# Eps inside the moments, X added by TensorE, and all weight halves made by GpSimd in a two-layer kernel

## The diff under test

1. The moments' tile gets a third group of statistics (count 0, mean 0, squares 128 * 1e-5), so that the variance has eps in it; the squares of the expert part run over a 129th column that holds the other eps, with the scale 1/128 in the activation. The separate VectorE operations for eps go.
2. TensorE adds X: identity times X opens the accumulation (PX), the projection closes it (P2). Moments and centring read the sum in PSUM; ScalarE copies it to X.
3. Both halves are centred ahead of the first modulation in layer 2 as well.
4. GpSimd makes all eight high halves, and the first low rest no longer waits for the first maxima.
5. The products with zeros become tasks (WARM) at the same places and counts; only the count ahead of the expert part goes from 26 to 21. The other tasks keep their order.

```diff
 def moments(nc, steps, stats, mv, source, blocks):
     for t in blocks:
-        last = nc.vector.bn_stats(stats[:, t, :], source(t))
+        last = nc.vector.bn_stats(stats[:, t, 0:6], source(t))
     steps.then(last)
     for t in blocks:
         last = nc.vector.bn_aggr(mv[:, t, :], stats[:, t, :])
-    steps.then(last)
+    return last
...
-    def ask(self, variance, eps):
-        self.nc.vector.tensor_scalar(variance, variance, eps, None, ALU.add).then_inc(self.var_ready, 1)
+    def ask(self, variance):
+        variance.then_inc(self.var_ready, 1)
...
+        if kind == "PX":
+            wait_all(pe, w["x_biased"])
+            for t in att.blocks(*k):
+                pe.wait_ge(sem["p_ready"], self.sum_free(t))
+                nc.tensor.matmul(self.sums()[:, t, :], ident[:, :], sh["X"][:, t, :], start=True, stop=False)
         if kind == "P2":
+            self.slot("P1", *k).wait_read(pe)
+            wait_all(pe, w["out_ready"])
             for t in att.blocks(*k):
-                last = nc.tensor.matmul(bank[:, t * D:(t + 1) * D], hT[:, t * P:(t + 1) * P], w["wo"][:, :],
-                                        start=True, stop=True)
+                last = nc.tensor.matmul(self.sums()[:, t, :], hT[:, t * P:(t + 1) * P], w["wo"][:, :], start=False,
+                                        stop=True)
+            last.then_inc(sem["sum_ready"], 1)
...
-        if kind == "P2":
-            wait_all(dve, w["x_biased"])
-            nc.vector.tensor_tensor(sh["X"][:, part, :], sh["X"][:, part, :],
-                                    bank.rearrange("p (t d) -> p t d", t=TB)[:, part], ALU.add).then_inc(slot.read, 1)
...
-        keep(pe, idle, 26 * BANK)
+        keep(pe, idle, self.WARM[0] * BANK)
...
         for n, half in enumerate(HALVES):
+            act.wait_ge(sem["centred"], n + 1)
+            nc.scalar.activation(self.shared["X"][:, span(half), :],
+                                 w["sums"][:, span(half), :], ACT.Copy).then_inc(sem["x_kept"], 1)
...
-                last = nc.scalar.activation(self.gh[:, t, :], self.h[:, t, :], ACT.Square,
+                last = nc.scalar.activation(self.u[:, t, 0:D + 1], self.h_wide[:, t, :], ACT.Square, scale=D ** -0.5,
                                             accum_out=self.squares[:, t:t + 1])
...
-    T.15.2 PV.3.0 PV.3.1 PV.3.2 PV.3.3 W3L.2 OT.3.0 OT.3.1 W3L.3 P1.0 P1.1 P2.0 P2.1
+    T.15.2 PV.3.0 PV.3.1 PV.3.2 PV.3.3 W3L.2 OT.3.0 OT.3.1 W3L.3 PX.0 PX.1 P1.0 P1.1 P2.0 P2.1
...
             def high(pool, e):
-                pool.wait_ge(loaded["w12_second"], 32)
-                nc.gpsimd.tensor_copy(m["high"][:, :, cols], m["raw"][:, :, cols])
+                pool.wait_ge(loaded["w12_first" if e < EH else "w12_second"], 32)
+                nc.gpsimd.tensor_copy(m["high"][:, :, cols], m["raw"][:, :, cols]).then_inc(ready["high"], 1)
...
                 if kind == "LOW":
-                    if k[0] == 0:
-                        pool.wait_ge(A.sem["max_ready"], 1)
                     low(pool, *k)
...
             act = Once(act)
-            def high(act, e):
-                act.wait_ge(loaded["w12_first"], 32)
-                nc.scalar.activation(m["high"][:, :, cols], m["raw"][:, :, cols], ACT.Copy)\
-                    .then_inc(ready["high"], 1)
```

More of the change, by code:

```diff
@@ L215, with ask_elsewhere, wait_moments @@
 class Rstd:
+    EPS, SQUARES_EPS = 1e-5, 1e-6
     def __init__(self, nc, sem, name, power):
-        self.nc, self.power = nc, power
+        self.nc, self.power_tile = nc, power
         self.var_ready, self.rstd_ready = sem(f"{name}_var_ready"), sem(f"{name}_rstd_ready")
-        self.asked = self.given = 0
-    def ask(self, variance, eps):
+        self.asked = self.read = self.given = 0
+    def ask(self, variance):
         self.asked += 1
-        self.nc.vector.tensor_scalar(variance, variance, eps, None, ALU.add).then_inc(self.var_ready, 1)
+        self.read += 1
+        variance.then_inc(self.var_ready, 1)
         return self.asked
-    def ask_mean(self, total, scale, eps):
+    def ask_elsewhere(self):
         self.asked += 1
-        self.nc.vector.tensor_scalar(total, total, scale, eps, ALU.mult, ALU.add).then_inc(self.var_ready, 1)
         return self.asked
+    def wait_moments(self, dve):
+        dve.wait_ge(self.var_ready, self.read)
     def wait(self, dve, asked):
@@ L238, in gpsimd, with power, centre @@
         pool.wait_ge(self.var_ready, self.given)
-        self.nc.gpsimd.tensor_tensor(out, variance, self.power[:, 0:variance.shape[-1]], ALU.pow)\
-            .then_inc(self.rstd_ready, 1)
-def centre(nc, steps, out, source, mv, mods, blocks):
+        self.power(out, variance)
+    def power(self, out, variance):
+        self.nc.gpsimd.tensor_tensor(out, variance, self.power_tile[:, 0:variance.shape[-1]], ALU.pow)            .then_inc(self.rstd_ready, 1)
+def centre(nc, out, source, mv, mods, blocks):
     for t in blocks:
-        last = nc.vector.scalar_tensor_tensor(out[:, t, :], source[:, t, :], mv[:, t, 0:1], mods[:, 1, :],
+        last = nc.vector.scalar_tensor_tensor(out[:, t, :], source[t], mv[:, t, 0:1], mods[:, 1, :],
                                               ALU.subtract, ALU.mult)
-    return steps.done(last)
+    return last
 def shift(nc, out, rstd, mods, blocks):
@@ L336, in __init__ @@
         name = att.name
-        self.stats = sb(f"{name}_stats", [P, TB, 6])
+        self.stats = shared["stats"]
         self.mv = sb(f"{name}_mv", [P, TB, 2])
@@ L365, in transposed_bank, with sums, sum_free @@
         return banks[:, S_BANKS + (last + j) % T_BANKS if j < T_BANKS else j - T_BANKS, :], n + 1 - RING
+    def sums(self):
+        return self.shared["banks"][:, 0:TB, 0:D]
+    def sum_free(self, t):
+        last, bank = self.transposed(self.att.heads - self.att.per, 0), (t - S_BANKS) % RING
+        return max(n for n in range(last, last + self.att.per * len(self.att.units)) if (n - last) % RING == bank) + 1
     def head_keys(self, h):
@@ L381, in tensor @@
         dk = att.dk
[L382 to L385, removed]
+        if kind == "WARM":
+            n, *task = k
+            if task == ["PV"]:
+                bank = pv
+            elif task[0] == "T":
+                bank, before = self.transposed_bank(self.transposed(*task[1:]))
+                wait(pe, sem["p_ready"], before)
+            else:
+                slot = self.slot(*task)
+                slot.wait_free(pe)
+                bank = slot.bank
+            sh["clock"].keep(pe, bank, n * BANK)
         if kind in self.KINDS:
@@ L389, in tensor @@
             if kind == "HT":
-                sh["clock"].keep(pe, pv, att.keep["HT1" if k[0] else "HT"])
                 pe.wait_ge(sem["hn_ready"], k[0] + 1)
@@ L393, in tensor @@
             if kind in ("QB", "KB"):
-                if kind == "KB" and k[0] == 0:
-                    sh["clock"].keep(pe, pv, att.keep["KB"])
                 self.slot("HT", *k).wait_read(pe)
@@ L398, in tensor @@
             if kind in ("Q", "K"):
-                if k[0] == 0:
-                    sh["clock"].keep(pe, pv, att.keep[kind])
                 for half in range(len(HALVES)):
@@ L406, in tensor @@
                 wait_all(pe, w["v_ready"])
-            if kind == "S":
-                first = att.causal and k == (0, 0, 0)
-                sh["clock"].keep(pe, pv, 4 * BANK if first else att.keep["S"][k[0]])
             if kind == "M":
-                if k[0] in (0, att.tiles - 1) and att.keep["M" if k[0] else "M0"]:
-                    slot.wait_free(pe)
-                    sh["clock"].keep(pe, bank, att.keep["M" if k[0] else "M0"])
                 pe.wait_ge(sem["max_ready"], k[0] + 1)
             if kind == "OT":
-                if not att.causal and k[0] == att.groups - 1:
-                    slot.wait_free(pe)
-                    sh["clock"].keep(pe, bank, att.keep["OT"])
                 pe.wait_ge(sem["ot_ready"], att.copies * (sum(k) + 1))
@@ L603, in vector @@
         dk = att.dk
-        if kind in ("QB", "KB", "V", "S", "M", "OT", "P2"):
+        if kind in ("QB", "KB", "V", "S", "M", "OT"):
             slot = self.slot(kind, *k)
@@ L725 @@
     PAIRED = tuple(range(LATE, CHUNKS - 2))
+    WARM = 21, 2
     LATE_BEHIND, HIGH_BEHIND, DOWN_BEHIND = 10, 1, 3
@@ L736, in __init__ @@
         self.rstd = sb("moe_rstd", [P, 2, TB])
-        self.h = sb("moe_h", [P, TB, D])
+        self.h_wide = sb("moe_h", [P, TB, D + 1])
+        self.h = self.h_wide[:, :, 0:D]
         self.gh, self.yn, self.yT = shared["attn"], shared["hn"], shared["hT"]
@@ L877, in down @@
             product.then_inc(sem["down_done"], 1)
-        keep(pe, idle, 2 * BANK)
+        keep(pe, idle, self.WARM[1] * BANK)
         pe.wait_ge(sem["y_high_ready"], len(HALVES))
@@ L912, in scalar @@
         for n, half in enumerate(HALVES):
+            act.wait_ge(sem["centred"], n + 1)
+            nc.scalar.activation(self.shared["X"][:, span(half), :],
```

(110 more changed lines are left out.)

54 lines of the change are left out of this document (12 added, 42 removed).

## What the kernel has to compute

```
h = layernorm(x, eps=1e-5) * (1 + ca) + sa;  x = x + ga * attention(h)     # 16 causal heads, alibi
h = layernorm(x, eps=1e-5) * (1 + cb) + sb;  x = x + gb * moe(h)           # y = h * rsqrt(mean(h*h) + 1e-6) * w
h = layernorm(x, eps=1e-5) * (1 + ca) + sa;  x = x + ga * attention2(h)    # a second layernorm, 8 full heads
h = layernorm(x, eps=1e-5) * (1 + cb) + sb;  x = x + gb * fp4_ffn(h)       # blockwise FP4 quantized
```

## Baseline

| | |
|---|---|
| time, median of 3 runs | 219.04 us (218.89 to 234.73) |
| the profiled execution's own time | 218.24 us |
| span of its slowest core (core 1) | 216.5 us |
| span of the fastest core (core 3) | 209.2 us |
| mean granted clock, core 1 / core 3 | 0.960 / 1.000 |
| PE busy | 197.5 us (91%) |
| DVE busy | 154.7 us (71%) |
| ACT busy | 114.1 us (53%) |
| POOL busy | 84.9 us (39%) |
| chain that ended last | PE 58%, DVE 17%, ACT 10%, DMA 5% |

### Its profile

One profiled execution on the slowest core, in us unless ns is written; L12 is line 12 of the kernel. 1 busy time (PEld: TensorE's weight loads), 2 busy tenths in 40 slices (PEclk: granted clock), 3 DMA queues, 4 the chain that ended last, 5 costly groups with the idle time before them and its releaser, 6 DMA issues.

```text
span 216.5 us, 2997 instructions; the slowest of 8 cores (209.2 to 216.5 us)
## 1 busy us (share of the span) xinstructions
PE 197.5 (91%) x982; PEld 121.5 (56%) x982; DVE 154.7 (71%) x456; ACT 114.1 (53%) x225; POOL 84.9 (39%) x100
## 2 busy tenths in 40 slices
PE   7996999999989889999999998987989999998873
PEld 2533765666655437776666685444556556173443
DVE  1555666868865476899998683956999756359883
ACT  2664669595857535553635453143379566562240
POOL 8100265696846444796999734410000001001000
PEclk9999589999999999999999999999999995899799
DMA  4899700000000053069900000000000000000001
GB/s 112 217 257 324 262 6 2 0 3 0 0 3 3 0 147 102 3 167 245 242 23 5 0 0 0 0 0 5 0 0 0 2 3 0 0 0 0 0 3 48
DMA packets 9085, 11.82 MB, mean 55 GB/s; under 512 B 2839, under 2 KB 5847, under 8 KB 9070
## 3 DMA queue, kind: packets, MB, share of 16 engines
q1 hardware_dynamic: 8350, 10.85, 18.2%
q10 hardware_dynamic: 720, 0.79, 1.4%
HBM read 11.35 MB, written 0.28 MB: 54 GB/s over the span
## 4 chain that ended last, share of the span: by engine, by line
PE 58%; DVE 17%; ACT 10%; DMA 5%; issue 3%; SPq 3%; POOL 2%; DVEq 0%
PE banks L836 11%; PE banks L478 8%; PE banks L460 7%; PE banks L497 6%; DMA w_raw<-in_W2T 5%; PE banks L875 4%; SPq L152 3%; PE banks L442 3%; ACT a_pt L575 3%; PE banks L191 2%; PE banks L513 2%; PE banks L464 2%; ACT a_head_keys L562 1%; PE banks L1819 1%; PE banks L867 1%
## 5 line engine op out<-in xcount | busy, mean ns | idle before, releaser
L191 PE MATMUL banks<-zeros_bf 128*128 128x512 bf16 x138 | 36.7, 400 | 1.4 <-POOL zeros_bf L1620 1.4
L637 DVE CUSTOM_DVE_ANT_0 last_weights<-banks,mask 128x256 bf16<-128x256 f32 (+2 forms) x64 | 28.0, 487 | 12.3 <-PE banks L460 12.1
L575 ACT ACTIVATE a_pt<-banks 128x384 f32<-128x384 f32 (+1 forms) x48 | 23.0, 546 | 4.3 <-PE banks L478 3.9
L191 PEld LDWEIGHTS banks<-zeros_bf 128*128 128x128 bf16 x138 | 13.7, 103 | 17.4 <-issue 5.4
L640 DVE TENSOR_REDUCE c_negmax<-banks 128x1 f32<-128x512 f32 x32 | 20.3, 684 | 3.8 <-PE banks L460 3.6
L239 POOL TENSOR_TENSOR f_rstd<-f_mv,power 128x2 f32<-128x2 f32 x2 | 1.5, 728 | 51.3 <-DVE f_mv L225 51.3
L575 ACT ACTIVATE c_pt<-banks 128x512 f32<-128x512 f32 x32 | 17.3, 605 | 8.0 <-PE banks L478 7.8
L1617 POOL TENSOR_TENSOR w_low<-w_raw,w_high 128x704 fp32r<-128x704 f32 x8 | 13.4, 1696 | 18.9 <-DVE maxparts L651 18.7
L478 PE MATMUL banks<-qs,a_head_keys 128*128 128x256 f32 (+2 forms) x64 | 18.1, 356 | 1.8 <-ACT a_pt L575 0.8
L836 PE MATMUL banks<-moe_y_high,w_high 128*128 128x512 f32 x44 | 18.6, 423 | 0.6 <-DVE moe_u L1036 0.4
L460 PE MATMUL banks<-a_head_keys,qs 128*128 128x256 f32 (+2 forms) x64 | 18.8, 380 | 0.0
(11 more groups left out here) (247 smaller groups left out, 409.6 us busy)
## 6 DMA issues: line engine op xcount, KB each, us to landing
moe_rows<-moe_share_dram SPq DMA_DIRECT2D x8, 256.0 KB, 7.5
w_raw<-in_W1T SPq DMA_DIRECT2D x2, 704.0 KB, 10.4
w_raw<-in_W2T SPq DMA_DIRECT2D x2, 704.0 KB, 12.3
moe_rows<-moe_share_dram SPq DMA_DIRECT2D x4, 192.0 KB, 6.6
w_raw<-in_W3P SPq DMA_DIRECT2D x1, 704.0 KB, 14.4
w_single<-in_W3S SPq DMA_DIRECT2D x1, 704.0 KB, 15.4
wv_wide<-in_Wv SPq DMA_DIRECT2D x1, 512.0 KB, 3.6
moe_rows<-moe_share_dram SPq DMA_DIRECT2D x4, 128.0 KB, 7.1
```

The costliest lines, as they stand in the source:

```text
L191: self.nc.tensor.matmul(bank[:, 0:n], self.zeros[:, 0:P], self.zeros[:, 0:n], start=True, stop=True)
L575: nc.scalar.activation(sh["pt"][:, g % 2, h % 4, start:start + width], self.transposed_bank(n)[0][:, 0:width], ACT.Exp)\
L637: last = nc.vector.tensor_tensor_reduce(sums, bank[:, c:c + keys], sh["mask"][:, S - keys:S], 1.0, LOWEST, ALU.add, ALU.max, top)
```

## Measured

Change in run time: -3.2%.

The change as made takes 212.98 us (median of 10 runs, 211.60 to 214.86) against 220.82 us of the kernel before in the same calls (10 runs). The ratio is 0.9679, with a 95% interval of 0.9622 to 0.9736: about 7 us off. Measured once more, beside other runs of before, it took 213.68 against 219.07 us (ratio 0.9754, 0.9671 to 0.9836). In some executions the cores of one die run slower at a lower clock, and the ratios leave these out, but the profiled executions of before, of the halves taken back and of the gap filled are among them, so what their clocks suggest is held against the ratios and against the clocks of the other runs.

What follows compares the result with a forecast made beforehand. The prediction took ScalarE's in-order wait with TensorE's gap, and the all-on-path stretch between attention and experts, as limits. Terms 2.5 + 1.2 + 0.9 + 0.5 = 5.1 us off 219.0 gave 213.9 us, between 211.0 and 217.5.

Steps and rivals of the forecast that it cites:

- ScalarE's wait: First attention: moving the halves removes ScalarE's 1.94 us transfer wait and 0.79 us half ahead of modulation evictions; 2.5 us off.
- The clock: Behind TensorE's idle time in the first attention, most cores keep the full clock; valued at 1.7 us, counted as 1.2.
- Between attention and experts: X adds and eps operations leave the path, 1.5 us; four added products cost 0.6 us; net 0.9 us off.
- The later normalizations: Normalizations after the expert part's start: their separate eps operations leave, giving 0.5 us off.
- The fear that GpSimd slows VectorE's small operations: GpSimd's copies slow VectorE's small operations, helping eat all but the TensorE wait; part of the 220.5 us case.
- the case for the other side: Lower clock granted elsewhere and GpSimd slowing VectorE eat the gain: 220.5 us; slower by over 2% given chance 0.06.
- The clock falling elsewhere: The lower clock is granted again in the tail or second attention, costing a dip more; part of the 220.5 us case.

## Afterwards

### Why the prediction was right

The prediction was 213.9 us (211.0 to 217.5); the median is 212.98 us against 220.82 us of the kernel before, ratio 0.9679 (0.9622 to 0.9736). The saving was larger than forecast, 7.1 us by the ratio for 5.1; the time came out nearer, in part because the kernel before took 220.82 us in these runs and not the 219.0 that the forecast started from. The main cause is the order of ScalarE's work in the first attention: its first weight half stood ahead of the modulation evictions and waited for the transfer of the weights, which held TensorE up; in the stage behind, six of eight cores had a granted clock near half. Moving the halves to GpSimd alone (with the first low rest no longer held back) gave 214.55 us against 220.05, ratio 0.9808 (0.9745 to 0.9872). Leaving them on ScalarE and only placing the first one later gave the same, 214.82 us, ratio 0.9785 (0.9704 to 0.9867). The rest of the change alone, with the halves taken back, gave 217.78 us, ratio 0.9872 (0.9759 to 0.9986).

- **ScalarE's wait, 2.5 us.** The first half's wait for its transfer, and the half itself, were to go from ahead of the modulation evictions. Right in kind, and sized too large. The wait differs by core, as the transfer lands at different times: the first modulation eviction started at 19.2 to 22.6 us before and at 18.0 to 18.8 us after, on core 1, from which the 2.5 us were read, 1.8 us earlier (20.14 and 18.31 us). That an idle engine takes the work was not what mattered: with the 3 us of halves still on ScalarE, but behind the evictions, the gain was the same. ScalarE's queue keeps strict order by the Trainium skill, "TensorE: Matmul & The Clock Gate", table at its head; the trace agrees, as the evictions, ready by then, started only at 20.14 us on core 1, behind the wait of 1.94 us and the half of 0.79 us.
- **The clock, 1.7 us counted as 1.2.** With TensorE's gap gone, most cores were to keep the full clock in the stage behind it. Right, and sized too small. Six of eight cores had a granted clock of 0.50 to 0.64 at 24 to 28 us before, behind a gap on TensorE of 1.35 to 4.08 us (1.78 on core 1); after, all eight had 1.00. Those six took 7.6 to 9.1 us from the first modulation eviction to the first product of the maxima, where the two with the full clock took 6.0: 1.6 to 3.1 us. The clocks of the other runs say the same: in the runs that the ratio of the halves moved alone rests on, the slowest core had a mean granted clock of 0.961 before and 0.976 with the halves moved (medians), which is 3.3 us of 217 by my estimate, while the fastest core, at 0.99 or more in nearly all of them, went only from 209.6 to 208.6 us. By this estimate, which takes in the whole kernel, the clock was the larger part on the slowest core and the wait the smaller. With the gap filled by products with zeros and the wait left in, the keys' product started no earlier, four cores kept the full clock and took 6.0 to 6.2 us, the other four did not, and the kernel took 219.52 us, ratio 0.9929 (0.9865 to 0.9992). What makes the clock fall on a core is not settled: it also fell behind gaps of 0.40 and 0.54 us on two cores of the kernel with the halves taken back, and stayed full behind 0.57 and 0.78 us on two cores of before. The level of 0.5 is 1.2 GHz, and 1.00 is 2.4. The Trainium skill, "TensorE: Matmul & The Clock Gate", section "What's actually happening", says that the gate follows how busy TensorE has recently been and knows these two levels; the trace agrees as to the levels (0.50 and 1.00), and the filling, which kept 1.00 on four cores where two had it, agrees in direction.
- **The two together** were put at 3.7 us; moving the halves alone gave 1.92% of 220 us, 4.2 us (2.8 to 5.6). That the sum of the two came near was luck in part: the wait was taken too large and the clock too small.
- **Between attention and experts, 1.5 us less 0.6.** VectorE's adds of X and of eps were to leave, and TensorE's products of X to come in. Both terms were near. From the projection to the experts' first product it became 7.7 us from 8.9 on core 1 (1.2 us), and the products of X cost 0.4 us ahead of the projection (2.30 us from the transposes of the heads, 1.91 before). Net 0.8 us for 0.9.
- **The later normalizations, 0.5 us.** Their separate eps operations were to leave. Too small. In layer 2, VectorE on core 1 takes 7.6 us from the first add of X to the last normalized block (130.23 to 137.85 us), 8.5 us before (135.01 to 143.55): 0.9 us. Four eps operations of 0.17 us and their waits leave, and both halves being centred first may take further waits out; the two were not tried apart.
- **The rest in sum.** The prediction had 1.4 us behind the halves; these stages give 1.7 us, and the kernel with the halves taken back 1.28% of 220 us, 2.8 us (0.3 to 5.3), too wide an interval to say where more would come from.
- **The fear that GpSimd slows VectorE's small operations** was right as a mechanism and stood only in the case for the other side: it has no term in the sum. The split of the first maxima took 0.8 to 2.4 us on the eight cores after, 0.37 us before. With GpSimd's first low rest held until these maxima the split took 0.37 us on every core, and the kernel 212.17 us where the change as made took 213.68 beside it. Of the six runs of the change as made three lay at 212.5 to 212.8 us and three at 214.5 to 215.0, so the 1.5 us are rough. The long split also left TensorE idle, and on the slowest core of the kernel after the clock was 0.50 from 28 to 31 us behind such a wait of 1.11 us, while three other cores with 1.16 to 1.24 us kept it. So the change gave a part of its gain back; the saving was still larger than the sum, as the terms of the clock and of the later normalizations were sized too small.
- **The clock falling elsewhere** did occur in single cores (0.96 at 152 to 192 us on cores 0, 1 and 4 after), but no more than before (0.91 on cores 1, 2 and 7, 0.96 on core 4). Why the clock falls there, and on other cores in other runs, was not tried and stays open; after the change the slowest core, at a mean clock of 0.984, took 4.0 us more than the fastest, at 1.000 (210.4 and 206.4 us).

### What to carry to other kernels

An engine that works in order pays for a wait with all that stands behind it: before giving work to another engine, look whether a task that waits for a transfer stands ahead of one that needs none, and try its place first. Price a gap on TensorE by the stage behind it as well, by comparing cores that kept the clock with cores that did not. And before taking away a wait that "only" holds back an idle engine, look for what it protects: here two operations of 0.2 us.

### What the runs showed of the hardware that was not expected

A VectorE copy of 128x16 (0.18 us) and a subtraction of two 128x16 tiles (0.19 us) took up to 1.66 and 1.60 us, ending with GpSimd's instruction on 128x704 tiles; a maximum with the mask over a bank of PSUM (128x512) took 0.68 us beside GpSimd's subtraction and 0.69 us with GpSimd idle. The Trainium skill, "SBUF — State Buffer", section "Who interferes with whom", says that a VectorE instruction with two inputs in SBUF contends with a GpSimd instruction that reads SBUF, that one in a two-port mode, which a cast can enter, does so too, the one that comes second being blocked for the whole of the other's instruction, and that a VectorE instruction with at most one input in SBUF, outside those modes, does not contend; the trace agrees in all three (1.60, 1.66 and 0.68 us).

Within one profiled execution of before, two cores of the same program had their first modulation eviction 3.4 us apart (19.2 and 22.6 us), behind waits of 0.94 and 4.23 us for one transfer, and their first product of the maxima 6.4 us apart (25.2 and 31.6 us): the clock, 1.00 on the one and 0.50 on the other, went with 3.1 us of the difference (9.1 us from eviction to product against 6.0).
